# Attention scores as 24-row matmuls on four row strips instead of 96-row matmuls

**Profile.** The page is one execution under the profiler, slowest core; times in us unless marked ns, Lnnn a source line. Parts: engine busy times, 40 slices in busy tenths (PEclk is TensorE's granted clock), DMA queues, the critical chain, the costliest instruction groups (busy, mean ns, idle before and its releaser), DMA issues. The chain is left out here.

```text
span 1318.9 us, 25856 instructions
## 1 busy us (share of the span) xinstructions
PE 1008.7 (76%) x6840; PEld 757.6 (57%) x6841; DVE 738.1 (56%) x2321; ACT 569.7 (43%) x1242; POOL 690.6 (52%) x959
## 2 busy tenths in 40 slices
PE   4576664599989888889989897366533999998885
PEld 1254453387878777777877786355531555554443
DVE  5258886265655555555555554377773444444776
ACT  6334553254545444444444453265541444442110
POOL 6277776466656555566555562267770000005885
PEclk9668865599999998999889898555555999999998
DMA  4000000477777777667767673655323222221222
GB/s 135 26 1 0 0 1 0 124 161 181 161 151 169 157 155 157 152 148 141 155 147 158 135 165 65 220 183 188 121 74 106 70 69 68 71 64 47 77 79 64
DMA packets 167605, 143.35 MB, mean 109 GB/s; under 512 B 14209, under 2 KB 158978, under 8 KB 167554
## 3 DMA queue, kind: packets, MB, share of 16 engines
q1 hardware_dynamic: 144306, 122.20, 39.4%
q10 hardware_dynamic: 19152, 12.17, 3.0%
q0 software_dynamic: 4096, 8.40, 2.1%
HBM read 79.79 MB, written 50.33 MB: 99 GB/s over the span
## 5 line engine op out<-in xcount | busy, mean ns | idle before, releaser
L650 PE MATMUL s_ps<-queries,keys 96*128 96x256 f32 (+1 forms) x2048 | 319.1, 301 | 63.1 <-DMA keys<-split_parts 57.6
L650 PEld LDWEIGHTS s_ps<-queries,keys 96*128 96x128 f32 x2048 | 280.3, 201 | 99.3 <-issue 80.5
L765 ACT COPY second_sb<-s_ps 128x768 f32<-128x768 f32 x256 | 204.4, 798 | 254.3 <-PE s_ps L650 250.1
L714 DVE TENSOR_TENSOR prod<-s_ps,second_sb 128x768 f32<-128x768 f32 x256 | 233.5, 948 | 20.6 <-ACT second_sb L765 20.0
L706 DVE TENSOR_TENSOR rot_parts<-job_ps,rot_table 128x512 f32<-128x512 f32 x128 | 88.4, 691 | 260.2 <-PE job_ps L630 260.2
L735 POOL TENSOR_TENSOR rot<-rot_parts 128x256 f32<-128x256 f32 x128 | 93.8, 732 | 193.8 <-DVE rot_parts L706 193.8
L744 POOL TENSOR_SCALAR_AFFINE_SELECT prod<-prod 128x512 f32<-128x512 f32 x256 | 162.2, 634 | 49.3 <-DVE prod L714 46.4
L1411 POOL DMA_INDIRECT f_routed<-expert_results,f_place_at x64 | 69.8, 1091 | 225.7 <-DVE f_place_at L1367 208.4
L630 PE MATMUL job_ps<-n_sb,wproj 128*128 (+1 forms) x512 | 157.7, 436 | 8.9 <-DVE rot_parts L706 8.0
L663 PE MATMUL yT_ps<-prod,vpad 128*32 128x256 f32 (+1 forms) x2048 | 110.3, 333 | 1.5 <-POOL prod L744 1.5
L630 PEld LDWEIGHTS job_ps<-n_sb,wproj 128*128 128x128 f32 x512 | 97.7, 212 | 23.6 <-DVE rot_parts L706 13.0
(11 more groups left out here) (181 smaller groups left out, 1582.1 us busy)
## 6 DMA issues: line engine op xcount, KB each, us to landing
split_parts<-split SPq DMA_DIRECT2D x64, 512.0 KB, 5.6
queries<-split_parts SPq DMA_DIRECT2D x96, 256.0 KB
keys<-split_parts SPq DMA_DIRECT2D x384, 64.0 KB
xs<-expert_rows SPq DMA_DIRECT2D x95, 64.0 KB, 1.7
expert_results<-res ACTq DMA_DIRECT2D x95, 64.0 KB, 1.6
x_sb<-in_L_attn_x SPq DMA_DIRECT2D x16, 256.0 KB, 2.7
xT<-n_sb SPq DMA_DIRECT2D x16, 256.0 KB, 10.2
yT<-n_sb SPq DMA_DIRECT2D x16, 256.0 KB, 2.4
```

The lines of the kernel that those rows point to most:

```text
L650: last = pe.matmul(dst[:, i, j * T:j * T + T - j * P], lhsT=keys[bb][0:ROWS, kind, m, 2 * (k % 2) + i, j * P:(j + 1) * P], rhs=queries[bb] ...
L714: dve.tensor_tensor(prod[:, (k // 2) % 2, 2 * (k % 2):2 * (k % 2) + 2, 0:TRI], s1_ps[k % 2][:, :, 0:TRI], second[:, k % 2, :, :], ALU.mult ...
L765: act.copy(second[:, k % 2, :, :], s2_ps[:, :, 0:TRI]).then_inc(second_out, 1)
```

**Timings so far.**

| what | before |
|---|---|
| median of 3 runs | 1316.24 us (1315.78 to 1329.62) |
| profiled execution: span | 1318.9 us |
| PE, PEld busy | 1008.7, 757.6 us |
| DVE, ACT, POOL busy | 738.1, 569.7, 690.6 us |
| score matmuls (L650), x2048 | 319.1 us, 301 ns each |
| score matmuls, first and last start | 261.2 and 824.8 us |
| DMA queue q1 | 144306 packets, 122.20 MB |

**Reference program.**

```python
q1, k1, q2, k2, v = (proj(W) for W in (Wq1, Wk1, Wq2, Wk2, Wv))   # (x @ W.T), split in heads
q1, k1, q2, k2 = (_apply_rotary(a, cos, sin) for a in (q1, k1, q2, k2))
s1 = jnp.einsum('bqhd,bkhd->bhqk', q1, k1)
s2 = jnp.einsum('bqhd,bkhd->bhqk', q2, k2)
pattern = jnp.where(causal, s1 / D * (s2 / D), 0.0)
y = jnp.einsum('bhqk,bkhd->bqhd', pattern, v).reshape(B, T, C)
return y @ Wout.T
```

**Patch.** Each score matmul takes one head alone, 24 rows (three slots of 8), and reads them at partition 0, 32, 64 or 96: the strip is `2 * kind + side`, with side the first or second head of a step. The keys need no zeros, so the zeroing at the start goes and keys and queries shrink to one layout. Within a kind the matmuls go key block by key block, alternating the two strips. The rows of the projections are reordered so that the 8 features of a head are 8 partitions apart within a half of the array, and the parts spilled to DRAM come back in rows of 8 KB (8 steps x 256 tokens) in 16 loads a batch, instead of 15 loads with 1 KB pieces; the parts are stored by four transfers a batch instead of two.

```diff
+HALF = 2
+PAIRS = H // HALF
+STACKED = 3 * DK
+HIGH_AT = (1, 0)
...
-        queries = [sb(f"queries{bb}", [P, 2, HM, T], FP32R) for bb in range(UB)]
-        keys = [sb(f"keys{bb}", [P, 2, HM, HS, T], FP32R) for bb in range(UB)]
+        queries = [sb(f"queries{bb}", [P, PAIRS, T], FP32R) for bb in range(UB)]
+        keys = [sb(f"keys{bb}", [P, PAIRS, T], FP32R) for bb in range(UB)]
...
+            def stack(bb, qk, side, kind):
+
+                rows = spilled[bb, qk, side].rearrange("kind part (d x) t -> kind part d (x t)", d=DK)
+                strip = (2 * kind + side) * STRIP
+                into = (queries, keys)[qk][bb][strip:strip + STACKED, :, :].rearrange("p x t -> p (x t)").bitcast(FP32)
+                sp.dma_start(into[0:2 * DK, :], rows[kind].rearrange("part d f -> (part d) f")).then_inc(stacked_in[bb], 16)
+                sp.dma_start(into[2 * DK:STACKED, :], rows[kind, HIGH_AT[qk]]).then_inc(stacked_in[bb], 16)
...
-                        sp.dma_start(spilled[bb, qk].rearrange("part kind p t -> p part kind t"), split[bb][:, qk, :, :, :].bitcast(FP32)).then_inc(split_out[qk][bb], 16)
+                        for side in range(HALF):
+                            half = slice(side * P // HALF, (side + 1) * P // HALF)
+                            sp.dma_start(spilled[bb, qk, side].rearrange("kind part p t -> p (kind part) t"),
+                                         split[bb][half, qk, :, :, :].rearrange("p kind part t -> p (kind part) t").bitcast(FP32)).then_inc(split_out[qk][bb], 16)
...
-                for kind, dst, done in ((1, s2_ps, s2_done), (0, s1_ps[k % 2], s1_done)):
-                    if kind == 1:
-                        wait(pe, second_out, n)
-                    else:
-                        wait(pe, prod_done, n - 1)
-                    for i in range(2):
-                        for j in range(J):
-                            last = pe.matmul(dst[:, i, j * T:j * T + T - j * P], lhsT=keys[bb][0:ROWS, kind, m, 2 * (k % 2) + i, j * P:(j + 1) * P],
-                                             rhs=queries[bb][0:ROWS, kind, m, j * P:T], start=True, stop=True)
-                    last.then_inc(done, 1)
+                for kind, bank, reused, passed_to in ((1, s2_ps, (second_out, n), s2_done), (0, s1_ps[k % 2], (prod_done, n - 1), s1_done)):
+                    wait(pe, *reused)
+                    for j in range(J):
+                        for side in range(HALF):
+                            strip = (2 * kind + side) * STRIP
+                            last = pe.matmul(bank[:, side, j * T:j * T + T - j * P], lhsT=keys[bb][strip:strip + STACKED, k, j * P:(j + 1) * P],
+                                             rhs=queries[bb][strip:strip + STACKED, k, j * P:T], start=True, stop=True)
+                    last.then_inc(passed_to, 1)
...
-            act.copy(keys[1][:, :, :, :, :].rearrange("p kind m s t -> p (kind m s t)"), zero[:, :].to_broadcast([P, cells])).then_inc(keys_zero, 1)
```

More of the change, by code:

```diff
@@ L105, in token_program @@
                 phase_mix_and_tanh(nc, io, x_sb, n_sb, ident, mixT, minus_half, passed, tanh_consts, attention_consts)
-            spilled = nc.dram_tensor("split_parts", (UB, 2, 2, 2, P, T), FP32, kind="Internal").ap()
+            spilled = nc.dram_tensor("split_parts", (UB, 2, HALF, 2, 2, P // HALF, T), FP32, kind="Internal").ap()
             phase_attention(nc, n_sb, passed, spilled, attention_consts)
@@ L536 @@
 STRIP = P // HS
-SLOT_PARTS = ((0, 0), (0, 1), (1, 0))
-SLOTS = len(SLOT_PARTS)
-ROWS = SLOTS * STRIP
+HALF = 2
+PAIRS = H // HALF
+STACKED = 3 * DK
+HIGH_AT = (1, 0)
 TRI = J * (J + 1) // 2 * P
@@ L565, in phase_attention @@
         wproj, wv, table, consts_in = attention_consts
-        zero = sb("zero", [P, 1])
         xT = sb("xT", [P, 2, UB, T])
@@ L579, in phase_attention @@
         yT_ps = ps("yT_ps", [P, T])
-        zero_set, keys_zero = sem("c_zero"), sem("c_keys_zero")
+        vpad_zero = sem("c_vpad_zero")
         xT_in = [sem("c_xT0"), sem("c_xT1")]
@@ L590, in phase_attention @@
         JOBS, STEPS = 4, 8
-        COPIES = SLOTS + SLOTS * HS
+        COPIES = 2 * 2 * HALF * 2
         SKEW = 2
@@ L595, in _ @@
         def _(sp):
-            sp.wait_ge(keys_zero, 3)
+            def stack(bb, qk, side, kind):
[4 more added lines that the diff above has]
+                sp.dma_start(into[2 * DK:STACKED, :], rows[kind, HIGH_AT[qk]]).then_inc(stacked_in[bb], 16)
             def turn(t, par, lo, hi):
@@ L606, in turn @@
                         sp.wait_ge(rest_done, b * JOBS + 2 * qk + 2)
-                        sp.dma_start(spilled[bb, qk].rearrange("part kind p t -> p part kind t"), split[bb][:, qk, :, :, :].bitcast(FP32)).then_inc(split_out[qk][bb], 16)
+                        for side in range(HALF):
+                            half = slice(side * P // HALF, (side + 1) * P // HALF)
+                            sp.dma_start(spilled[bb, qk, side].rearrange("kind part p t -> p (kind part) t"),
+                                         split[bb][half, qk, :, :, :].rearrange("p kind part t -> p (kind part) t").bitcast(FP32)).then_inc(split_out[qk][bb], 16)
                     wait(sp, s1_done, (b - 1) * STEPS)
                     for qk in range(2):
[L610 to L615, removed]
-                            else:
-                                for s in range(HS):
-                                    sp.dma_start(keys[bb][k * STRIP + s * DK:k * STRIP + (s + 1) * DK, :, :, s, :].rearrange("p kind m t -> p (kind m) t").bitcast(FP32),
-                                                 rows[s * DK:(s + 1) * DK, part]).then_inc(stacked_in[bb], 16)
+                        sp.wait_ge(split_out[qk][bb], t * 16 * HALF + 16 * HALF)
+                        for kind in range(2):
+                            for side in range(HALF):
+                                stack(bb, qk, side, kind)
             turns(sp, turn, NU, SKEW)
@@ L641, in scores @@
                 n = b * STEPS + k
-                m = k // 2
-                for kind, dst, done in ((1, s2_ps, s2_done), (0, s1_ps[k % 2], s1_done)):
-                    if kind == 1:
-                        wait(pe, second_out, n)
-                    else:
-                        wait(pe, prod_done, n - 1)
-                    for i in range(2):
-                        for j in range(J):
-                            last = pe.matmul(dst[:, i, j * T:j * T + T - j * P], lhsT=keys[bb][0:ROWS, kind, m, 2 * (k % 2) + i, j * P:(j + 1) * P],
-                                             rhs=queries[bb][0:ROWS, kind, m, j * P:T], start=True, stop=True)
-                    last.then_inc(done, 1)
+                for kind, bank, reused, passed_to in ((1, s2_ps, (second_out, n), s2_done), (0, s1_ps[k % 2], (prod_done, n - 1), s1_done)):
+                    wait(pe, *reused)
+                    for j in range(J):
+                        for side in range(HALF):
+                            strip = (2 * kind + side) * STRIP
+                            last = pe.matmul(bank[:, side, j * T:j * T + T - j * P], lhsT=keys[bb][strip:strip + STACKED, k, j * P:(j + 1) * P],
+                                             rhs=queries[bb][strip:strip + STACKED, k, j * P:T], start=True, stop=True)
+                    last.then_inc(passed_to, 1)
             def values(b, bb, m):
@@ L694, in _ @@
         def _(dve):
-            dve.memset(keys[0][:, 0, :, :, :].bitcast(FP32), 0.0).then_inc(keys_zero, 1)
             dve.wait_ge(consts_in, 48)
@@ L719, in _ @@
         def _(pool):
-            pool.memset(zero[:, :], 0.0).then_inc(zero_set, 1)
-            pool.memset(keys[0][:, 1, :, :, :].bitcast(FP32), 0.0).then_inc(keys_zero, 1)
             for bb in range(UB):
                 last = pool.memset(vpad[bb][:, :], 0.0)
-            last.then_inc(zero_set, 1)
+            last.then_inc(vpad_zero, 1)
             def turn(t, par, lo, hi):
@@ L737, in turn @@
                                 pool.wait_ge(high_done, n + 1)
-                                pool.tensor_tensor(split[bb][:, j // 2, 1, j % 2, :], rot[:, j % 2, :],
-                                                   split[bb][:, j // 2, 0, j % 2, :].bitcast(FP32), ALU.subtract).then_inc(rest_done, 1)
+                                high = HIGH_AT[j // 2]
+                                pool.tensor_tensor(split[bb][:, j // 2, j % 2, 1 - high, :], rot[:, j % 2, :],
+                                                   split[bb][:, j // 2, j % 2, high, :].bitcast(FP32), ALU.subtract).then_inc(rest_done, 1)
                         if lo <= 1 <= hi:
@@ L749, in _ @@
         def _(act):
-            act.wait_ge(zero_set, 1)
-            cells = 2 * HM * HS * T
-            act.copy(keys[1][:, :, :, :, :].rearrange("p kind m s t -> p (kind m s t)"), zero[:, :].to_broadcast([P, cells])).then_inc(keys_zero, 1)
-            act.wait_ge(zero_set, 2)
+            act.wait_ge(vpad_zero, 1)
             def turn(t, par, lo, hi):
@@ L774, in turn @@
```

(15 more changed lines are left out.)

**Forecast.** TensorE's ring (some 2.75 us) and the eviction ring (about 2.9) were to bound the attention stage, 3.15 us a pair with waits instead of 3.64; 0.49 x 128 = 63 us saved, zeroing gain offset by key waits: 1253 us, range 1210 to 1305.

**Outcome.** Change in run time: +2.8%.

The changed kernel takes 1354.16 us (median of 4 runs, 1352.75 to 1365.34) against 1321.34 us (4 runs, 1315.78 to 1329.62) for the kernel before in the same comparison: a ratio of 1.028, 95% interval 1.020 to 1.036, so it is slower by 33 us.

The account below looks back on a forecast made before the run.

Parts of the forecast that it names:

- TensorE's round: Attention stage: TensorE's fixed sequence per pair of steps falls from 3.64 to some 2.75 us, 3.15 us with waits between engines.
- 0.6 forecast: Attention stage: the eight score matmuls of a step, heads overlapping on different strips, need perhaps 0.6 instead of 1.0 to 1.1 us.
- The gain of 63 us: Attention stage: 0.49 us saved on each of 128 pairs of steps, 63 us in all.
- The few us expected from keys that need no zeros: Start of the kernel: no zeroing of keys saves a few us, which the forecast let longer key waits eat.
- The transfers: Attention stage: DMA engines, 72% busy, are no floor above 2.7 us a pair; less time to hide loads costs a few us.
- The way to the other side: Attention stage: transfers bind, waits drop TensorE's clock from 0.95, matmuls double in length, perhaps 1345 us; chance of slower 0.09.

**Why the prediction was wrong.**

The main cause of the slowdown is the transfers that bring the stacked queries and keys back from DRAM. Without its loads the change saved 53 us, but what the loads cost the kernel rose from 78 to 164 us, 86 us more. What makes the loads of the changed kernel slow is where they land, in 16 or 8 neighbouring partitions at a time: in the trace an 8 KB packet, one row of a load, took 837 ns on average. When the same transfers with the same rows were sent to partitions 8 or 16 apart, the matmuls left alone (the tiles are zeroed once at the start and the scores are then of mixed-up rows), the packets took 429 ns and the kernel 1251.01 us instead of 1354.16.

- **TensorE's round, right in size.** TensorE goes round score matmuls, a projection job, score matmuls and a values block. The prediction had this pair of scoring steps fall from 3.64 to 3.15 us, since the two heads of a kind would overlap on their strips. Measured were 3.26 us in an undisturbed stretch of the changed kernel, and 3.25 and 3.15 us with the loads left out. The even step's score block went from 0.98 to 0.76 us, against 0.6 forecast, and the odd step's from 1.14 to 0.65 with a short wait in it. That it is the overlap of the strips, and not something else in the new order, was not tested by a run.
- **The gain of 63 us, right in kind.** With the loads of all but the first two batches left out in both kernels, the change is worth 1242.97 - 1190.23 = 53 us. It lies 10 us below the forecast, about the distance of the changed kernel's two runs (1185.53 and 1194.93 us). The few us expected from keys that need no zeros did not show: the first score matmul started 3.5 us later than before.
- **The transfers, the step that failed.** The prediction took from the DMA engines' 72% that they are no floor above 2.7 us a pair, and let the new loads eat only a few us. The first half was wrong before anything got slower. 72% of the undisturbed pair of 3.64 us is 2.6 us, which fits that bound, but the share was read in a stretch with waits, where a pair took 563.6 / 128 = 4.40 us: the engines were busy 0.72 x 4.40 = 3.2 us a pair, as long as the whole pair that was forecast. (Of the 564 us from the first score matmul to the last, 128 undisturbed pairs are only 466; with the loads left out the stage of the kernel before took 748.5 - 263.6 = 485 us.) The second half was wrong too: a share belongs to the layout it was read from. After the change the queue moved 182 instead of 216 GB/s while its engines were busy, and the engines' time rose to 0.83 x 590.8 / 128 = 3.8 us a pair, longer than TensorE's round of 3.26. The waits for keys rose from 35.7 to 57.3 us in 400 us, with the longest at 7.4 us. The loads cost the kernel 86 us more where a few had been allowed.
- **The way to the other side, right.** Named as the strongest one, at 1345 us and with a chance of 0.09 for slower, was that waits for transfers break TensorE's run and its clock falls from 0.95. That happened: 0.77 over 150 us, and 0.50 for some 9 us behind a 3 us wait, with matmuls of nearly twice the length (2.08 us for a job instead of 1.13). The clock follows the waits and not the lighter matmuls: without loads it was 1.00 in the same stretch.
- **Longer rows, not the cause.** Sent to partitions apart, rows of 8 KB took 429 ns, 54 ns a KB, less than the 74 ns of the 1 KB packets in the kernel before. And with the same loads cut into pieces of 1 KB, to the same neighbouring partitions, the kernel was no faster: 1381.69 us, 1.039 times the kernel before on the same chip (with 8 KB rows 1.028). SyncE's issue of a load was longer there (552 and 681 ns instead of 302 and 322), and how much of the time that cost was not separated.

What stays open: the kernel before also sent its keys, half of the bytes it loaded, to 8 neighbouring partitions at a time, and its queries to 32. So landing in few partitions is not new as such, and no run puts the old destinations under the new matmuls; the nearest is that 1 KB packets took 85 ns in the new places and 74 ns in the old ones. Of the 86 us, 34 are longer waits of TensorE for keys; how much of the rest is the low clock behind them was not separated. And no layout was tried that puts each row where the strips need it and still spreads a load over many partitions.

**What to carry to other kernels.**

Here, small contractions on row strips made the matmuls cheap, but what feeds them was gathered in few partitions; count, for each transfer, how many partitions it reaches and how far apart, not only bytes and row length. Turn a busy share into time with the length of the stretch that it was read in, waits included, and not with the pace of an undisturbed round. A DMA share is a bound only as long as the transfers stay as they were: if a change redraws them, take their speed from the most similar transfer in the trace and ask whether they still land within the shortened period. Where TensorE waits some us for data, add the stretch at half clock behind the wait to its price.

**What the runs showed of the hardware.**

- The same 16 loads a batch took 837 ns for an 8 KB packet into neighbouring partitions and 429 ns with the rows 8 or 16 partitions apart; the kernel's time differed by 103 us, with nothing else changed but a zeroing at the start, the values that are scored, and a longer issue of the loads (471 and 564 ns instead of 302 and 322).
- Cutting a load's rows from 8 KB into 1 KB pieces raised SyncE's issue from 302 to 552 ns for 16 rows and from 322 to 681 ns for 8 rows. The kernel took 1.039 times the time of the kernel before (1.031 to 1.046) instead of 1.028 (1.020 to 1.036).
- A 3 us wait of TensorE was followed by some 9 us at a granted clock of 0.50, although it was busy nearly throughout (6.65 of 6.80 us, then 2.00 of 2.00); without the loads it stayed at 1.00 from 400 to 550 us with the same 24-row matmuls.
